# Reading the expert numbers of the pair tiles ahead, during the full tiles

### What does this kernel compute?

```python
x = x + tanh(g_xattn) * attention(layernorm(x), ctx, ctx, Wq, bq, Wk, bk, Wv, bv)
h = layernorm(x)                                   # 4096 tokens x 128
route = sigmoid(h @ Wr + br)                       # 8 experts
y = 0
for e in range(8):                                 # each token counts for its argmax expert alone
    mask = argmax(route, axis=1) == e
    y = y + mask * (gelu(h @ W1[e]) @ W2[e])       # 128 -> 512 -> 128
x = x + tanh(g_ffn) * y * max(route, axis=1)
```

### Which lines change?

On TensorE and ScalarE the register loads for tiles 5 to 16 stay where they are. From tile 16 on, a load stands ahead of every full tile instead of every second tile: nine loads, ahead of `down(16)` to `down(24)` on TensorE and at `normalise_tile(17)` to `normalise_tile(25)` on ScalarE. The first eight read two places each (17 and 18, ... 31 and 32) and the ninth reads three (33 to 35). The pair tiles have no such load any more. Each of the 19 places has a register of its own. On VectorE the five loads for the second halves move from tiles 21 to 29 to tiles 16 to 20, into ten registers. The waits on `table_ready` follow the places that are read: the first load that needs the last stage stands ahead of `down(20)` on TensorE, at `normalise_tile(21)` on ScalarE and at tile 16 on VectorE. SyncE and GpSimd are not touched.

```diff
-    SECOND_AT = range(0, PAIRED, 2)
-    READ_STAGE = {j: min(s for s, (_, t) in enumerate(STAGE_TILES) if j + min(AT_ONCE, FFN_TILES - j) <= t or s == LAST_STAGE)
-                  for j in range(READ_FIRST, FFN_TILES, AT_ONCE)}
+    AHEAD_FROM = 17
+    PLACE_READS = {first - 1: (first, AT_ONCE) for first in range(READ_FIRST, AHEAD_FROM, AT_ONCE)}
+    PLACE_READS.update({FULL - 1 - i: (FFN_TILES - 3 - 2 * i, 3 if i == 0 else AT_ONCE) for i in range(9)})
+    SECOND_READS = {16 + i: AT_ONCE * i for i in range(PAIRED // AT_ONCE)}
...
+        def read_stage(first, n):
+            return min(s for s, (_, end) in enumerate(STAGE_TILES) if first + n <= end or s == LAST_STAGE)
...  ScalarE
-                if j in READ_STAGE:
-                    experts_of(j, AT_ONCE, READ_STAGE[j])
+                if j - 1 in PLACE_READS and j < AHEAD_FROM:
+                    experts_of(*PLACE_READS[j - 1])
+                if AHEAD_FROM <= j <= FULL:
+                    experts_of(*PLACE_READS[j - 1])
...  VectorE
-                if j + 4 - FULL in SECOND_AT:
-                    experts_of_seconds(j + 4 - FULL)
+                if j in SECOND_READS:
+                    experts_of_seconds(SECOND_READS[j])
...  TensorE
+            ahead_regs = [pe.alloc_register(f"ahead{m}") for m in range(FFN_TILES - AHEAD_FROM)]
...
+            def experts_of(first, n):
+                if first == 0:
+                    regs = first_regs
+                elif first < AHEAD_FROM:
+                    regs = w_regs[first // AT_ONCE % 2]
+                else:
+                    regs = ahead_regs[first - AHEAD_FROM:first - AHEAD_FROM + n]
+                pe.wait_ge(table_ready, read_stage(first, n) + 1)
+                pe.reg_load(regs, weights_at[0:1, first:first + n])
...
-                if j + 1 in READ_STAGE:
-                    experts_of(j + 1, AT_ONCE, READ_STAGE[j + 1])
+                if j in PLACE_READS:
+                    experts_of(*PLACE_READS[j])
                 down(j)
```

More of the change, by code:

```diff
@@ L64, in attention_moe @@
     PAIR_BATCHES = [(0, 4), (4, 4), (8, 3)]
-    SECOND_AT = range(0, PAIRED, 2)
     AT_ONCE = 2
     READ_FIRST = BATCHES[0][2]
-    READ_STAGE = {j: min(s for s, (_, t) in enumerate(STAGE_TILES) if j + min(AT_ONCE, FFN_TILES - j) <= t or s == LAST_STAGE)
-                  for j in range(READ_FIRST, FFN_TILES, AT_ONCE)}
+    AHEAD_FROM = 17
+    PLACE_READS = {first - 1: (first, AT_ONCE) for first in range(READ_FIRST, AHEAD_FROM, AT_ONCE)}
+    PLACE_READS.update({FULL - 1 - i: (FFN_TILES - 3 - 2 * i, 3 if i == 0 else AT_ONCE) for i in range(9)})
+    SECOND_READS = {16 + i: AT_ONCE * i for i in range(PAIRED // AT_ONCE)}
     COUNT_STAGE = LAST_STAGE - 1
+    assert PLACE_READS[16] == (AHEAD_FROM, AT_ONCE) and PLACE_READS[FULL - 1] == (FFN_TILES - 3, 3)
+    assert READ_FIRST + 2 * 6 == AHEAD_FROM
     RSTD2_AT = {0: 1, 3: 2, 5: 3, 8: 4, 11: 5, 17: 6, 23: 7}
@@ L546, in _ @@
             act.dma_start(gates[:, 1:2], g_ffn.rearrange("(a d) -> a d", a=1)).then_inc(gates_in, 16)
-            w_regs = [act.alloc_register(f"wa{m}") for m in range(RING)]
+            w_regs = [act.alloc_register(f"wa{m}") for m in range(READ_FIRST)]
+            ahead_regs = [act.alloc_register(f"ahead{m}") for m in range(FFN_TILES - AHEAD_FROM)]
             w_at = {}
[L551 to L555, removed]
+            def experts_of(first, n):
+                regs = w_regs[0:n] if first < AHEAD_FROM else ahead_regs[first - AHEAD_FROM:first - AHEAD_FROM + n]
+                act.wait_ge(table_ready, read_stage(first, n) + 1)
+                act.reg_load(regs, weights_at[0:1, first:first + n])
+                for u, r in enumerate(regs):
                     w_at[first + u] = act.snap(r, min_val=0, max_val=(E - 1) * F)
@@ L680, in _ @@
             nc.scalar.activation(gelu_table[:], tanh_gates[:], ACT.Gelu)
-            experts_of(0, READ_FIRST, 0)
+            experts_of(0, READ_FIRST)
             act.wait_ge(expert_w_in, 16 * 2)
@@ L1041, in mask_repeats @@
                                             skip[0:n, p:p + 1], ALU.max)
-            second_regs = [dve.alloc_register(f"second{m}") for m in range(AT_ONCE)]
+            second_regs = [dve.alloc_register(f"second{m}") for m in range(PAIRED)]
             second_at = {}
@@ L1048, in experts_of_seconds @@
                 dve.wait_ge(table_ready, LAST_STAGE + 1)
-                dve.reg_load(second_regs[0:n], weights_at[0:1, at:at + n])
-                for u, r in enumerate(second_regs[0:n]):
+                dve.reg_load(second_regs[first:first + n], weights_at[0:1, at:at + n])
+                for u, r in enumerate(second_regs[first:first + n]):
                     second_at[first + u] = dve.snap(r, min_val=0, max_val=(E - 1) * F)
```

### What does the profiler show before the change?

One profiled execution on the slowest core, in us unless ns is written; L12 is line 12 of the kernel. 1 busy time (PEld: TensorE's weight loads), 2 busy tenths in 40 slices (PEclk: granted clock), 3 DMA queues, 4 the chain that ended last, 5 costly groups with the idle time before them and its releaser, 6 DMA issues.

```text
span 131.1 us, 4868 instructions
## 1 busy us (share of the span) xinstructions
PE 121.3 (93%) x1510; PEld 106.1 (81%) x1510; DVE 86.9 (66%) x534; ACT 90.0 (69%) x208; POOL 93.8 (72%) x144
## 2 busy tenths in 40 slices
PE   5997999999999897899999999999999999999970
PEld 2787588587586573899999999999999889999960
DVE  2879988989998999979666458972233463425130
ACT  0576768777797849788779597778776766685310
POOL 7737879688598787887868747777878787553453
PEclk9999999999999999999999999999999999999997
DMA  3989999994011015323412243243783864621000
GB/s 101 241 208 279 295 389 338 290 290 115 2 46 62 21 49 120 87 80 98 118 44 67 85 128 100 56 129 99 206 232 108 227 180 133 183 77 34 18 20 20
DMA packets 24947, 17.62 MB, mean 134 GB/s; under 512 B 6790, under 2 KB 21834, under 8 KB 24922
## 3 DMA queue, kind: packets, MB, share of 16 engines
q1 hardware_dynamic: 22514, 13.01, 37.6%
q0 software_dynamic: 2176, 4.27, 9.5%
q10 hardware_dynamic: 232, 0.04, 0.2%
HBM read 12.50 MB, written 5.03 MB: 134 GB/s over the span
## 4 chain that ended last, share of the span: by engine, by line
PE 76%; DVE 10%; issue 6%; ACT 4%; POOL 1%; ACTq 0%; DVEq 0%; POOLq 0%
PE banks_o L1549 18%; PE banks_v L1537 8%; PE banks_o L1521 6%; PE bank_q L1537 5%; PE banks_v L1510 4%; PE bank_p L1537 4%; PE banks_o L1444 3%; PE banks_v L1420 3%; PE bank_s L1367 3%; PE bank_q L1400 3%; PE bank_x L1493 3%; PE bank_s L1409 2%; PE bank_x L1496 2%; PE bank_x L1383 2%; DVE rows L810 2%
## 5 line engine op out<-in xcount | busy, mean ns | idle before, releaser
L502 POOL DMA_INDIRECT scratch<-rows,row_at x32 | 31.4, 982 | 12.4 <-issue 6.9
L1070 DVE SCALAR_TENSOR_TENSOR tok<-banks_o,tok 128x128 f32<-128x128 f32 (+1 forms) x36 | 12.5, 349 | 31.2 <-PE banks_o L1549 18.4
L517 POOL DMA_INDIRECT out_dram<-tok x25 | 24.8, 993 | 7.6 <-issue 6.7
L1549 PE MATMUL banks_o<-w_sb,hT 128*128 x200 | 26.8, 277 | 0.2 <-issue 0.2
L1549 PEld LDWEIGHTS banks_o<-w_sb,hT 128*128 128x128 f32 x200 | 24.3, 192 | 0.3 <-issue 0.3
L560 ACT COPY w_now<-w_sb 128x512 f32 x36 | 21.7, 604 | 0.0
L621 ACT ACTIVATE tokn<-tok 128x128 f32<-128x128 f32 (+1 forms) x36 | 17.5, 488 | 3.1 <-DMA tok<-scratch 1.6
L517 POOL DMA_INDIRECT out_dram<-tok,token_at x11 | 10.7, 976 | 9.0 <-DVE tok L1070 5.6
L629 ACT ACTIVATE hT<-banks_v 128x512 f32<-128x512 f32 x18 | 10.7, 596 | 8.9 <-PE banks_v L1510 5.3
L604 ACT ACTIVATE probs<-bank_s,minus_max 128x64 f32<-128x64 f32 x32 | 7.4, 314 | 8.2 <-DVE minus_max L772 8.2
L1537 PE MATMUL banks_v<-toknT,w_now 128*128 128x128 f32 x96 | 12.8, 276 | 0.0
(11 more groups left out here) (223 smaller groups left out, 314.0 us busy)
## 6 DMA issues: line engine op xcount, KB each, us to landing
w_second<-in_L_ffn_W_dram SPq DMA_DIRECT2D x10, 256.0 KB, 3.2
w_sb<-in_L_ffn_W_dram SPq DMA_DIRECT2D x1, 2048.0 KB, 10.3
x_all<-in_x_dram SPq DMA_DIRECT2D x7, 256.0 KB, 3.9
tok<-scratch SPq DMA_DIRECT2D x25, 66.0 KB, 2.0
ctx<-in_ctx_dram SPq DMA_DIRECT2D x8, 128.0 KB, 3.8
tok<-scratch SPq DMA_DIRECT2D x21, 33.0 KB, 3.1
scratch<-pad_rows SPq DMA_DIRECT2D x1, 528.0 KB
scratch<-rows,row_at POOLq DMA_INDIRECT x32, 2.5
```

The costliest lines, as they stand in the source:

```text
L502: nc.gpsimd.indirect_dma_start(out=scratch, out_offset=bass.IndirectOffsetOnAxis(ap=row_at[:, g * GT + t:g * GT + t + 1], axis=0), in_=row ...
L517: nc.gpsimd.indirect_dma_start(out=out_tok, out_offset=bass.IndirectOffsetOnAxis(ap=at, axis=0), in_=tok[j][0:n, 0:D], in_offset=None, bou ...
L1070: nc.vector.scalar_tensor_tensor(out=tok[j][0:n, 0:D], in0=y_ps[j % 2][0:n, :], scalar=tok[j][0:n, SCALE:TOKEN], in1=tok[j][0:n, 0:D], op0 ...
L1549: last = nc.tensor.matmul(y_ps[j % 2], hT[j % DEEP][:, c * P:(c + 1) * P], w2_sb[:, bass.ds(w_at[j] + c * D, D)], start=(c == 0), stop=(c ...
```

### How fast was the old version?

| | |
|---|---|
| time, median of 3 runs | 133.67 us (132.78 to 134.14) |
| the profiled execution | 132.91 us |
| its span, first to last instruction | 131.1 us |
| granted TensorE clock, mean share | 0.995 |
| busy share of the span: PE, DVE, ACT, POOL | 93%, 66%, 69%, 72% |
| full tiles and pair tiles on TensorE | from about 52 to 104 us, and from there to about 127 us |

### What was expected?

TensorE's pace per tile was taken as the bound, with register loads uncovered in pair tiles: 1.58 less 0.20 for tile 24 gives 1.4 us off the 133.67 us median, 132.3 us; range 131.4 to 133.2 us.

### What happened to the run time?

The edit saved 1.2% of the run time.

The changed kernel takes 131.99 us (median of 22 runs, 130.79 to 133.5), the kernel before, run beside it on the same chip, 133.27 us (22 runs, 132.25 to 134.56). The ratio is 0.988, with a 95% interval of 0.9849 to 0.9912: of 133.67 us that is 1.2 to 2.0 us less. The forecast was 132.3 us, 1.4 less.

A forecast was written before the change was run, and what follows sets the result against it.

The forecast's parts named there:

- Loads out of the pair tiles: TensorE, tiles 26, 28, 30, 32: each long step falls to a short one, 1.58 us less in sum.
- Loads into the full tiles: TensorE, loads added at tiles 17, 19, 21 and 23: cost nothing, as the array's queued work covers them.
- the 2.2 us lead: TensorE, full tiles: tile 22's load began 2.2 us ahead of down(22), taken as cover for 0.9 us of steps.
- The figure of 0.23 for ScalarE: ScalarE, full tiles: 0.23 us a tile still idle for TensorE after a tile with a load; counted for C.
- C: Rival, 6%: loads in every full tile eat the lead, steps over 1.95 us, 1.6 us slower, 135.3 us.
- The sign that ScalarE still idles before each gelu: Expected in the changed profile: ScalarE idle before each gelu in tiles 15 to 22.
- Tile 24: TensorE's load ahead of down(24) grows from two places to three: 0.20 us more, all in the open.
- My upper end of 0.25: Tile 24's load on TensorE: at most 0.25 us more, from a five-place load of 0.78 us.
- Tile 34 and the cold first products: TensorE: removing tile 34's load gains 0 to 0.05 us; first products after a load start cold, some 0.04 us each.
- VectorE, ScalarE, the waits on the table, GpSimd: Moved VectorE and ScalarE loads and table waits change nothing; GpSimd's last scatters follow TensorE.
- A: Rival, 18%: TensorE's sequencer stays the limit in pair tiles, steps of 2.2 us, 0.6 us less, 133.1 us.
- B: Rival, 6%: pair-tile gaps are not the loads', or the last scatters set the end; stays at 133.7 us.

The follow-up runs named there:

- Run 2: Changed kernel with ScalarE's and VectorE's loads left as before, only TensorE's moved: 131.67 us, ratio 0.9868 to the kernel before.
- run 3: Changed kernel with TensorE's loads left as before, only ScalarE's and VectorE's moved: 133.12 us, ratio 1.0002 to the kernel before.
- Run 6: Kernel before plus a TensorE load of two places ahead of down(25), down(27), ... down(33): 135.27 us, ratio 1.0182 to the kernel before.
- Run 7: Changed kernel plus a second TensorE load of two places ahead of each down(16) to down(23): 135.2 us, ratio 1.0184 to the kernel before.
- run 9: Kernel before, TensorE's pair-tile loads replaced by fours from places 24, 28, 32, ahead of down(24), down(27), down(31): 132.85 us, ratio 0.9902.
- run 5: Kernel before, TensorE's pair-tile loads replaced by fours from places 25, 29, 33, ahead of down(24), down(28), down(32): 133.74 us, ratio 1.009.
- run 11: Changed kernel with three places in each TensorE load ahead of down(16) to down(23), the third unused: 132.77 us, ratio 0.989 to the kernel before.
- run 12: Changed kernel with four places, from odd places, in each TensorE load ahead of down(16) to down(23): 134.63 us from two executions, ratio 1.0113.

### Why was the prediction right, and where its reasons were not?

**Loads out of the pair tiles: right, 1.58 predicted, 1.59 measured.** Run 2 has all of it with TensorE's part alone, run 3 none of it without. Run 6 gives the same price in the other direction, 0.41 a load.

**Loads into the full tiles: free, as predicted, but for a reason that doesn't hold.** I took the 2.2 us lead of the earlier trace rows, which is that of tile 22, as the cover. At tile 16, where the loads begin, there was none: 0.92 us from the load to `down`, no more than one row. Run 7 put a second load there and lost 16.42 - 14.20 = 2.22 us between tiles 16 and 23 (89.02 to 105.44, against 89.08 to 103.28), and 1.91 - 1.05 = 0.86 at tile 16 already. What hides a load in every tile is the 0.33 us that TensorE's sequencer has to spare per tile beside one load; I had only the 1.90 us steps of tiles with and without a load, which can't show how near the edge is; that this term came out at nothing was luck to that extent. The figure of 0.23 for ScalarE, on which I let C rest, played no part: run 2, without ScalarE's moved loads, has the same steps as the changed kernel. The sign that ScalarE still idles before each gelu failed at tiles 20 and 22, whose gelu follows the copy at once; the idle time, 0.30 and 0.38 us, stands ahead of the normalising just before, and the steps are those of before.

**Tile 24: 0.20 predicted, 0.29 measured.** This term was mis-sized. I took the third place from SyncE. TensorE's load went from 0.533 us to 0.767, and the register copy behind it from 0.038 to 0.080, which makes 0.28. The step of the copy I had not counted at all. My upper end of 0.25 came from the five places of the earlier trace rows; run 9 suggests why that was no bound, since those five begin at place 0, and four of them may have come in one go; this is not shown, as 0.33 and 0.23 for the fifth would make 0.56 and not 0.78.

**Tile 34 and the cold first products: 0 to 0.05 and 0.04 each predicted, 0.07 measured at tile 34.** The first products are at 0.28 us now; their share lies inside the 1.59 and isn't seen apart.

**VectorE, ScalarE, the waits on the table, GpSimd: nothing predicted, nothing measured** (run 3, and the last scatter 2.43 us behind tile 34's `residual2` in both kernels).

**The rivals.** A (steps of 2.2 us) is refuted by the seven steps of 2.03 us on average, 1.98 to 2.07. B is refuted by runs 2, 3 and 6. The gaps are the loads'. A queue of 64 instructions, as the Trainium skill has it in "Advanced Engine Details and Errata", section "Engine Queue Depths", with the remark "complicated with tiling", did not hide them. Whether the 40 or so that I counted ahead of the load were all that the queue takes, or all that the sequencer had got out by then, no run here shows. C did not happen, but its mechanism is real: it begins not at one load a tile but 0.33 us further on, between a load of three places and one of four. Nothing in my working gave that distance.

**The sum.** 1.4 us predicted, 1.36 by the steps, 1.2 to 2.0 by the timed ratio, 1.0 by the medians at equal clock. That the steps come so near is in part luck: tile 24 cost 0.09 more than its term and tile 34 gave a little more than its own. The lower end of the range, 132.0 less 0.7, would have been 131.3.

### What carries over to other kernels?

A register load in front of a matmul is paid on the engine's sequencer; add up what the sequencer must do per tile and compare it with the array's time per tile. A lead that a trace shows in one tile can be what this difference built up, and need not be there in the tile where the loads begin. Where loads must be read late, put them into stretches where one instruction keeps the array long, and count the register copy with them. Before moving them, see whether they can read four places from a multiple of four: three loads in that form were worth nearly as much as the whole move.

### What did the runs show of the hardware that had not been expected?

A register load's time depends on how many places it reads and on where it begins. On TensorE, one place took 0.307 us, two 0.53, three 0.77, four from an odd place 1.00 to 1.16, so about 0.23 to 0.28 for each further place; four from a multiple of four took 0.33, hardly more than one. The start alone does not do it: the second loads of run 7 that read two places from 16 and from 20 took 0.65 and 0.56 us, no less than the 0.53 to 0.64 of those that begin elsewhere. Whether four is the unit, or a longer stretch would come in one go as well, was not tried. The Trainium skill, in "Runtime: NRT & Kernel Launch", section "Instruction fetch mechanics", gives about 200 ns for a register "even for bulk"; it speaks of the runtime's own loads, from HBM, while the places here lie in SBUF, the core's own memory. The rows of runs 5, 11 and 12 come near to that with 0.23 to 0.28 us per further place; those of run 9 don't agree, with 0.33 us for four.

The same load also varies: the eight loads of two places in the changed kernel took 0.532 to 0.686 us, and the eight of three places in run 11 0.770 to 0.996. Other engines' loads at the same moment are not enough to explain it. In run 2 ScalarE and VectorE have fewer loads in these tiles, and the eight still take 0.535 to 0.743 us; the longest, at 95.6 us, overlaps no load of ScalarE, VectorE or SyncE. The cause stays open.
